# Decoder layer with experts: six of eight tiles' shares added on TensorE, shares laid side by side, gathers held, last scales by a root and a Newton step

## The diff under test

Each row's place number becomes (p * 8 + tile) * 2 + k instead of k * 1024 + tile * 128 + p, so that the 16 shares that partition p needs lie side by side in HBM; a tile's two shares come in one transfer, 2 KB for each partition. For tiles 2 to 7, TensorE puts the residual into a PSUM bank as a product with the identity, and adds each share as a product with a diagonal matrix of the gate weights; VectorE makes the twelve diagonals after the last block, in the place of the first layer's weights. 24 products without use stand ahead of the sums. VectorE keeps the sums of tiles 0 and 1. The scales of the last group come from ScalarE's root, VectorE's reciprocal and one Newton step; VectorE normalises the last tile, ScalarE the others. A gather waits for the transpose of the block four before it, and stands ahead of a scatter where it stood behind one.

```diff
-                nc.gpsimd.iota(rows[:, :, :, D:D + 1].bitcast(I32), pattern=[[router.TOKENS, TOP], [P, TT], [0, 1]], base=n * T,
-                               channel_multiplier=1).then_inc(router.rows_made, 1)
+                nc.gpsimd.iota(rows[:, :, :, D:D + 1].bitcast(I32), pattern=[[1, TOP], [TOP, TT], [0, 1]], base=n * TT * TOP,
+                               channel_multiplier=router.TOKENS // P * TOP).then_inc(router.rows_made, 1)
...
+        LAST = TT - 1
+        IDLE = 24
+        ON_PE = list(range(GT, TT))
...
-        def load_share(queue, k, t):
-            src = shares[k * TOKENS + t * P:k * TOKENS + (t + 1) * P, :]
-            queue.dma_start(share[:, k * TT + t], src).then_inc(share_loaded[t], 16)
+        shares_of = shares.rearrange("(p j) d -> p j d", p=P)
+
+        def load_shares(queue, t):
+            queue.dma_start(share[:, t * TOP:(t + 1) * TOP], shares_of[:, t * TOP:(t + 1) * TOP, :]).then_inc(share_loaded[t], 16)
...
+                if b > EARLY + 1:
+                    pool.wait_ge(x_ps, b - 3)
                 if b >= XB:
-                    pool.wait_ge(x_ps, b - XB + 1)
                     pool.wait_ge(y_stored[(b - XB) % YB], 16 * ((b - XB) // YB + 1))
...
-            for b in range(EARLY, XB):
-                gather(b)
+            gather(EARLY)
+            gather(EARLY + 1)
             scatter(1)
-            scatter(2)
-            gather(XB)
-            for b in range(3, BLOCKS):
+            for b in range(2, BLOCKS):
+                gather(b + EARLY)
                 scatter(b)
-                gather(b + XB - 2)
-            for g in range(GROUPS):
+            for g in range(GROUPS - 1):
...
+            pe.wait_ge(res_loaded, 32)
+            pe.wait_ge(y_made, BLOCKS - 1)
+            for g in range(1, GROUPS - 1):
+                both = hps[:, g - 1, 0:GT * D]
+                nc.tensor.matmul(both, ident[:], of_group(g).rearrange("p t d -> p (t d)"), start=True, stop=False, skip_group_check=True)
+            nc.tensor.matmul(sum_of(LAST - 1), ident[:], at(LAST - 1), start=True, stop=False, skip_group_check=True)
+            pe.wait_ge(y_made, BLOCKS)
+            nc.tensor.matmul(sum_of(LAST), ident[:], at(LAST), start=True, stop=False, skip_group_check=True)
+            idle_products(yps[:, BLOCKS % 2, 0:P], IDLE)
+            pe.wait_ge(diagonals_made, TOP * len(ON_PE))
+            for t in ON_PE:
+                pe.wait_ge(share_loaded[t], 16)
+                for k in range(TOP):
+                    mm = nc.tensor.matmul(sum_of(t), diagonal(k, t), share[:, t * TOP + k], start=False, stop=k == TOP - 1, skip_group_check=True)
+                mm.then_inc(tile_sums, 1)
...
+            act.wait_ge(shared.ident_made, 2)
+            nc.scalar.activation(root[:, 0:1], ident[:, 0:1], ACT.Sqrt).then_inc(root_ready, 1)
...
+                    if t == LAST - GT:
+                        act.wait_ge(var_made, GROUPS)
+                        act.wait_ge(root_ready, 1)
+                        nc.scalar.activation(root[:, group(GROUPS - 1)], var[:, group(GROUPS - 1)], ACT.Sqrt).then_inc(root_made, 1)
+                    if t != LAST:
+                        nc.scalar.activation(at(t), sum_of(t), ACT.Identity, bias=shift[:, t:t + 1],
+                                             scale=rstd[:, t:t + 1]).then_inc(res_made, 1)
...
+            def make_diagonals():
+                ve.wait_ge(w_copied, BLOCKS)
+                for t in ON_PE:
+                    for k in range(TOP):
+                        dve.tensor_scalar(diagonal(k, t), ident[:], router.weight[:, k, t:t + 1], None, ALU.mult).then_inc(diagonals_made, 1)
...
+            def normalise_last():
+                of_last = group(GROUPS - 1)
+                ve.wait_ge(root_made, 1)
+                dve.reciprocal(guess[:], root[:, of_last]).then_inc(root_chain, 1)
+                ve.wait_ge(root_chain, 1)
+                dve.tensor_tensor(guess_var[:], var[:, of_last], guess[:], ALU.mult).then_inc(root_chain, 1)
+                ve.wait_ge(root_chain, 2)
+                dve.scalar_tensor_tensor(out=correction[:], in0=guess_var[:], scalar=-0.5, in1=guess[:], op0=ALU.mult, op1=ALU.mult).then_inc(root_chain, 1)
+                ve.wait_ge(root_chain, 3)
+                dve.scalar_tensor_tensor(out=rstd[:, of_last], in0=correction[:], scalar=1.5, in1=guess[:], op0=ALU.add, op1=ALU.mult).then_inc(root_chain, 1)
+                ve.wait_ge(root_chain, 4)
+                dve.tensor_tensor(shift[:, group(GROUPS - 1)], minus_mean[:, group(GROUPS - 1)], rstd[:, group(GROUPS - 1)],
+                                  ALU.mult).then_inc(rstd_made, 1)
+                dve.tensor_scalar(at(LAST), sum_of(LAST), mv[:, LAST, 0:1], rstd[:, LAST:LAST + 1],
+                                  ALU.subtract, ALU.mult).then_inc(last_made, 1)
```

More of the change, by code:

```diff
@@ L2073, in experts_pass @@
         shift = sb("shift", [P, TT])
+        root = sb("root", [P, TT])
+        guess = sb("guess", [P, GT]); guess_var = sb("guess_var", [P, GT]); correction = sb("correction", [P, GT])
         hps = psum("hps"); yps = psum("yps"); xps = psum("xps", 1); route = psum("route", 1)
@@ L2082, in experts_pass @@
         y_ps = sem("y_ps"); y_made = sem("y_made"); y_stored = [sem(f"y_stored{n}") for n in range(YB)]
+        tile_sums = sem("tile_sums"); diagonals_made = sem("diagonals_made"); last_made = sem("last_made")
+        root_ready = sem("root_ready"); root_made = sem("root_made"); root_chain = sem("root_chain")
         share_loaded = [sem(f"share_loaded{t}") for t in range(TT)]
@@ L2090, in experts_pass, with sum_of, diagonal @@
         group = lambda g: slice(g * GT, (g + 1) * GT)
+        LAST = TT - 1
+        IDLE = 24
+        ON_PE = list(range(GT, TT))
+        def sum_of(t):
+            if t < GT:
+                return at(t)
+            if t == LAST:
+                return yps[:, (BLOCKS - 1) % 2, 0:D]
+            g, n = t // GT, t % GT
+            bank = hps[:, g - 1] if g < GROUPS - 1 else xps[:, 0]
+            return bank[:, n * D:n * D + D]
+        diagonals = W1[:].rearrange("p e k n -> p (e k n)")
+        def diagonal(k, t):
+            j = k * len(ON_PE) + t - GT
+            return diagonals[:, j * P:(j + 1) * P]
         used = [len(range(n, BLOCKS, YB)) for n in range(YB)]
-        def load_share(queue, k, t):
-            src = shares[k * TOKENS + t * P:k * TOKENS + (t + 1) * P, :]
-            queue.dma_start(share[:, k * TT + t], src).then_inc(share_loaded[t], 16)
+        shares_of = shares.rearrange("(p j) d -> p j d", p=P)
+        def load_shares(queue, t):
+            queue.dma_start(share[:, t * TOP:(t + 1) * TOP], shares_of[:, t * TOP:(t + 1) * TOP, :]).then_inc(share_loaded[t], 16)
         @block.sync
@@ L2106, in _ @@
                 sp.wait_ge(y_stored[n], 16 * used[n])
-            for t in range(TT):
-                load_share(sp, 0, t)
+            for t in range(0, TT, 2):
+                load_shares(sp, t)
             for g in range(GROUPS):
-                sp.wait_ge(res_made, (g + 1) * GT)
+                sp.wait_ge(res_made, min((g + 1) * GT, LAST))
+                if g == GROUPS - 1:
+                    sp.wait_ge(last_made, 1)
                 sp.dma_start(outr[:, group(g)], of_group(g)).then_inc(stored, 16)
@@ L2287, in _ @@
                 act.wait_ge(y_stored[n], 16 * used[n])
-            for t in range(TT):
-                load_share(act, 1, t)
+            for t in range(1, TT, 2):
+                load_shares(act, t)
+            act.wait_ge(shared.ident_made, 2)
+            nc.scalar.activation(root[:, 0:1], ident[:, 0:1], ACT.Sqrt).then_inc(root_ready, 1)
             for g in range(GROUPS):
@@ L2293, in _ @@
                 for t in range(TT)[group(g)]:
-                    nc.scalar.activation(at(t), at(t), ACT.Identity, bias=shift[:, t:t + 1],
-                                         scale=rstd[:, t:t + 1]).then_inc(res_made, 1)
+                    if t == LAST - GT:
[5 more added lines that the diff above has]
+                                             scale=rstd[:, t:t + 1]).then_inc(res_made, 1)
         @block.vector
@@ L2348, in _, with add_shares @@
                             EARLY + 3: [lambda: mark(3)], EARLY + 4: [lambda: total(3)], EARLY + 6: [last_element["weights"]]})
[L2351 to L2360, removed]
+            def make_diagonals():
[3 more added lines that the diff above has]
+                        dve.tensor_scalar(diagonal(k, t), ident[:], router.weight[:, k, t:t + 1], None, ALU.mult).then_inc(diagonals_made, 1)
+            def add_shares():
+                for t in range(GT):
+                    ve.wait_ge(share_loaded[t], 16)
+                    for k in range(TOP):
+                        if k:
+                            ve.wait_ge(sums, t * TOP + k)
+                        dve.scalar_tensor_tensor(out=at(t), in0=share[:, t * TOP + k], scalar=router.weight[:, k, t:t + 1],
```

(16 more changed lines are left out.)

## The computation

```python
logits = xf @ gate_w + gate_b
gates, expert_idx = jax.lax.top_k(softmax(logits), 2)
h = relu(einsum('nc,ech->neh', xf, w1) + b1)
expert_out = einsum('neh,ehc->nec', h, w2) + b2
out = sum over the two chosen experts of gate * expert_out
x = layernorm(x + out)        # mean and variance over D = 256, eps 1e-5
```

## Baseline

| what | before |
|---|---|
| median of 3 runs (lowest to highest) | 451.72 us (447.01 to 454.2) |
| the profiled execution's own time | 450.76 us |
| its span, slowest core (core 5) | 449.0 us |
| spans of cores 0 to 7 | 437.6, 434.7, 433.1, 433.7, 446.8, 449.0, 435.6, 447.2 us |
| busy: PE, DVE, ACT, POOL | 383.9, 296.2, 208.7, 161.7 us |
| granted TensorE clock from 422 to 424, 424 to 426, 426 to 428 us | 1.00, 0.88, 0.50 |
| DMA from 428 to 430 us | 267 GB/s |

### Its profile

How to read it: one execution, slowest core, us unless ns; L and a number is a source line. 1 busy time by engine, 2 the same in 40 slices (tenths; PEclk the granted TensorE clock), 3 DMA queues, 4 the chain that set the end, 5 groups by cost and what they waited for, 6 DMA issues and landing times.

```text
span 449.0 us, 9605 instructions; the slowest of 8 cores (433.1 to 449.0 us)
## 1 busy us (share of the span) xinstructions
PE 383.9 (85%) x3366; PEld 312.8 (70%) x3366; DVE 296.2 (66%) x794; ACT 208.7 (46%) x587; POOL 161.7 (36%) x271
## 2 busy tenths in 40 slices
PE   6898988998989999999999999868798498999600
PEld 4576666666877888688867887646788397999500
DVE  1999897986577963978968796984673054333154
ACT  3434434453489764666466665630231233444203
POOL 5110202010035433341554336636357246553302
PEclk9989999998999999999999999999799799999955
DMA  6993080803005702030301039493213102520062
GB/s 153 288 281 144 27 256 2 226 35 93 3 1 156 144 1 95 0 95 3 107 36 49 1 111 307 123 275 105 59 48 92 43 27 76 155 75 28 13 187 93
DMA packets 35054, 45.07 MB, mean 100 GB/s; under 512 B 7516, under 2 KB 29279, under 8 KB 34112
## 3 DMA queue, kind: packets, MB, share of 16 engines
q1 hardware_dynamic: 30880, 36.04, 28.0%
q0 software_dynamic: 2976, 7.38, 5.2%
q10 hardware_dynamic: 1152, 1.05, 0.7%
HBM read 30.79 MB, written 14.58 MB: 101 GB/s over the span
## 4 chain that ended last, share of the span: by engine, by line
PE 62%; DVE 17%; ACT 5%; issue 4%; another core or an unknown queue 4%; DMA 3%; POOL 2%; ACTq 1%; DVEq 0%; POOLq 0%
PE g_ps L68 11%; PE e_hps L68 7%; PE e_yps L68 6%; PE c_ring L1371 6%; PE c_ring L1387 4%; PE c_score L1357 4%; PE c_ring L61 4%; PE c_ring L63 4%; PE c_ring L62 4%; PE g_grp L445 3%; ACT g_diagonal L618 2%; DVE c_top L1596 2%; DVE c_PT L1591 1%; DMA e_share<-expert_shares 1%
## 5 line engine op out<-in xcount | busy, mean ns | idle before, releaser
L1274 POOL TENSOR_SCALAR c_E<-c_E,c_recip 128x256 f32<-128x256 f32 x128 | 60.3, 490 | 76.4 <-DVE c_recip L1602 76.4
L1532 ACT ACTIVATE c_E<-c_score,c_bias 128x256 f32<-128x256 f32 x128 | 58.9, 482 | 3.4 <-DVE c_bias L1598 3.4
L68 PE MATMUL e_yps<-e_w,e_hT 128*128 x184 | 46.0, 396 | 5.6 <-ACT e_hT L2262 5.6
L68 PE MATMUL e_hps<-e_xbT,e_w_of_block 128*128 128x128 f32 x368 | 48.0, 286 | 2.3 <-DVE e_w_of_block L2312 1.8
L68 PEld LDWEIGHTS e_hps<-e_xbT,e_w_of_block 128*128 128x128 f32 x368 | 45.7, 202 | 2.6 <-ACT e_xbT L2252 2.0
L1371 PE MATMUL c_ring<-s_ident,c_E 128*128 128x128 f32 x256 | 40.2, 283 | 5.5 <-POOL c_E L1274 2.8
L2262 ACT ACTIVATE e_hT<-e_hps,e_b_cols 128x128 f32<-128x128 f32 x92 | 26.2, 368 | 40.1 <-PE e_hps L68 28.4
L2323 DVE TENSOR_TENSOR e_y_sb<-e_yps,e_b_rows 128x256 f32<-128x256 f32 x23 | 9.8, 424 | 50.5 <-PE e_yps L68 40.5
L68 PEld LDWEIGHTS e_yps<-e_w,e_hT 128*128 128x128 f32 x184 | 35.0, 200 | 10.5 <-issue 6.3
L1371 PEld LDWEIGHTS c_ring<-s_ident,c_E 128*128 128x128 f32 x256 | 27.5, 142 | 16.8 <-issue 7.4
L1596 DVE TENSOR_REDUCE c_top<-c_score 128x4 f32<-128x1024 f32 x32 | 38.9, 1214 | 0.2 <-PE c_score L1357 0.2
(11 more groups left out here) (266 smaller groups left out, 985.5 us busy)
## 6 DMA issues: line engine op xcount, KB each, us to landing
e_w<-in_L_ffn_w_dram SPq DMA_DIRECT2D x16, 512.0 KB, 7.0
cross_values<-g_staged SPq DMA_DIRECT2D x3, 1024.0 KB, 4.7
dispatched_rows<-s_unfilled SPq DMA_DIRECT2D x1, 3036.0 KB, 21.9
c_V<-cross_values SPq DMA_DIRECT2D x2, 1024.0 KB, 6.4
g_x_in<-in_x_dram SPq DMA_DIRECT2D x4, 256.0 KB, 8.0
g_contexts<-in_ctx_dram SPq DMA_DIRECT2D x4, 256.0 KB, 7.0
c_w_values<-in_L_xattn_w_kv_dram SPq DMA_DIRECT2D x2, 512.0 KB, 9.2
c_c_in<-in_ctx_dram SPq DMA_DIRECT2D x4, 256.0 KB, 5.2
```

The lines of the kernel that those rows point to most:

```text
L68: return nc.tensor.matmul(out, w, m, start=first, stop=last, skip_group_check=True)
L1274: ins = nc.gpsimd.tensor_scalar(e, e, recip[:, p % 4, j, tt:tt + 1], 1.0, ALU.mult, ALU.mult)
L1532: ins = nc.scalar.activation(E[:, p % 4, j, tt, :], score[:, 2 * (p % 2) + j, tt, :], ACT.Exp, bias=bias[:, p % 4, j, tt:tt + 1], scale=SCALE,
```

## Expected

The prediction took VectorE to bound the kernel's end once the shares had come. Its terms, -5.0 for adds, -1.0 for transfers and +0.7, summed to -5.3 us, giving 446 us, range 438.5 to 450.

## On the chip

About level: a run takes 0.49% less time than it did.

The changed kernel takes 448.06 us (median of 21 runs, 444.81 to 480.22), the kernel before 450.39 us (21 runs, 447.01 to 459.7). The ratio is 0.9951, with a 95% interval of 0.993 to 0.9971: 2.2 us or 0.5% faster. The profiled execution took 445.97 us, and its slowest core 444.2 us.

What follows compares the result with a forecast made beforehand.

Steps and rivals of the forecast that it cites:

- The adds: End of the kernel: twelve adds leave VectorE, 3 x 1.66 = 5.0 us, all of it on the path.
- The products: TensorE's twelve products at the end: 2.6 us at full clock, mostly hidden, only the last 0.4 us shows.
- The clock: TensorE's clock during the end's products, in doubt: 0.4 us shows at full clock, perhaps 1.5 us at half clock.
- The transfers: Share loads at the end: eight double-size issues in place of sixteen land the last share about 1 us sooner.
- The root, the Newton step and the split last pair: Last scales and normalisation: cost about what the power and two activations (1.09 us) did.
- The gathers and the stall: Middle: gathers' order hardly changes; the 6.87 us stall from 346.39 mostly stays, one chance in four it shrinks, bringing 438 us.

## Afterwards

### Why the prediction was right, and where it was not

Foretold were 446 us, between 438.5 and 450 us, with 5.3 us gained at the end of the kernel. The time came to 448.06 us against 450.39 us, by the ratio of 0.9951 a gain of 2.2 us. The direction and the range held, and so did the mechanism that carries the forecast, adds taken off VectorE where it was the bound. The size was too large: the term of the adds was too big, the term of the transfers had the wrong sign, and a shorter close was missed.

**The main cause of the gain** is that VectorE no longer makes the sums of six tiles. It was the bound behind the shares' landing, and a group of two tiles cost it 2.65 us with its four adds and costs 1.33 us without (both read from runs in which it never waits: the kernel before with only the share layout changed, and the changed kernel with half of TensorE's products). Three groups make 4.0 us. With the sums on TensorE, the idle products and the new last scales, and nothing changed in layout or gathers, the kernel took 0.9924 of the time before (0.9894 to 0.9954), not to be told from the whole change (0.9942 on the same chip). That run does not part the sums from the last scales; the traces do, with 4.0 us for the one and 0.3 us for the other.

**The adds** were put at 5.0 us, three groups of 1.66 us busy time. They are worth 4.0 us, as they had covered gaps between VectorE's small dependent steps. (One of the twelve, at 432.96 in the kernel before, also ran ahead of the last wait for shares, outside the 10.5 us that the forecast counted.) Busy time overstated the term by 1.0 us.

**The products** were put at 0.22 us each at full clock, from a row that shows eight in 1.74 us. That was misread: a float32 product leaves two records here (the twelve products of shares are 24 records), so the eight were four, and the twelve took 5.6 us, not 2.6. It did little harm, since most of them run while VectorE sums its own two tiles and takes its statistics: with six of the twelve left out, the stretch from the first add to the last normalisation fell only from 9.81 to 9.34 us, so the 0.4 us foretold for the path was right for the wrong reason.

**The clock** was left in doubt, between 0.4 us at full and 1.5 us at half clock. The 24 idle products decide it in the trace: without them the granted clock was 0.50 when the shares came, and the stretch from the first add to the last normalisation took 11.97 us instead of 9.81, twice the 1.1 us foretold between the two clocks. In the whole time it did not show: that kernel took 449.24 us (4 runs) where the kernel before took 451.38. On the slowest core of the profile they held it at 1.00. Where the shares came very late, they did not always: in a second profile of the changed kernel, on a core whose shares were 5.9 us on the way, the clock was 0.59 from 424 to 426.

**The transfers**, eight of double size in place of sixteen, were to bring 1.0 us by landing the last share sooner. This step failed in its sign. The last share does come sooner (on core 5 the loads' traffic ends some 8 us after the first issue instead of 10), but the end no longer waits for the last share; it waits for the first tiles, VectorE for tile 0 and, on the slowest core's chain, TensorE for tile 2. The first add comes 4.4 us after the first load issue instead of 3.0. With each tile split over both queues, so that the first did not travel beside the second, it came after 3.6 us: 0.8 us of the delay go with tiles 0 and 1 travelling side by side, the rest is open. The waits between the groups, 1.0 us in all, went away in exchange. The kernel with the layout alone changed took 1.0033 of the time before (0.9999 to 1.0067), and undoing the layout in the changed kernel left its end, from the first load issue on, as long as it was, 17.3 against 17.4 us. The Trainium skill, in "DMA: Bandwidth & Descriptors", section Bandwidth, has the rule to batch transfers to 1 MiB or more for at least three quarters of the peak. The throughput of the trace agrees with its direction, though both sizes (128 and 256 KB) are far below 1 MiB: 399 GB/s between 431 and 433 us on core 5, where the best 2 us of that core in the kernel before moved 339. For the first tile, which the end waits for, the measured arrival goes the other way.

**The root, the Newton step and the split last pair** were put at no gain. From the end of the last variance to the end of the last normalisation the kernel before took 2.2 us (442.59 to 444.76) and the changed one 1.9 us (439.20 to 441.12).

**Missed altogether**: from the last normalisation to the end of the span 4.26 us became 3.13 us, on every core. At the very end SyncE waits for TensorE's queue, 1.9 us before and 0.7 us after on the slowest core. Four products without use, put some 3 us ahead of the end of the kernel before, did not bring it (4.28 us), nor did the layout alone (4.26 us); the kernel with the sums and last scales alone has it (3.12 us). Which part of these does it is open.

**The gathers and the stall.** The gathers' new order was to change hardly anything, and the stall near 350 was to stay mostly. The first was read rightly from the code: but for the eighth block's gather, which moves from ahead of the second scatter to behind it, the sequence of gathers and scatters is the one of before, so no gather stands ahead of a scatter that it followed. Both held: ScalarE still stands for some 7 us near 350, and the changed kernel with the old order of gathers took 0.9935 of the time before (0.9896 to 0.9974). One thing points the other way. The longest stretch of the eight cores from the gather of block 5 to the last scatter is 84.6 to 85.8 us in the six profiles with the new order, and 85.2 to 88.7 us in the five with the old one (medians 84.8 and 85.7). With one execution each and so small a difference in the code this shows no gain, but about 1 us on the slowest core is possible.

The parts read in the traces add up: -4.0 for the adds, +0.5 for the products, -1.0 for the waits between groups, -0.3 for the last scales, +1.4 for the late first tile and -1.1 at the close make -4.5 us. The timed gain is 2.2 us, its interval ends at 3.2 us, and a second timing of the same kernel gave 0.58% or 2.6 us (0.26% to 0.9%). Why some 1.3 to 2.3 us do not reach the time of the slowest core is open. How much is missing is itself uncertain: at the second timing the two medians, 449.71 and 445.79 us, lie 3.9 us apart. The stalls in the blocks, of 78 to 89 us for what takes 74 us without a stall, differ by more than that from core to core and run to run, and so does the arrival of the first tile: in the second profile one core waited 5.1 us for it, another 4.0. That either hides the gain was not tested.

### What to carry to other kernels

Busy time of the operations removed was an upper bound here (5.0 us busy, 4.0 us gained): compare the pitch of a group with and without them, in a run where the engine never waits. Before widening transfers, ask whether the consumer waits for the first piece or for the last; here the gain of the last was paid with the first. When work moves to an idle TensorE, look at the granted clock when it starts: the idle products that held it were worth 2.2 us of the end in the traces here, though the few timed runs did not show it. Read its duration per product and not per record.

### What was not expected of the hardware

The granted clock has a third value. Windows of 2 us on core 3 of the changed kernel (us, PE busy, PEld, DVE, ACT and POOL busy with counts, PEclk, DMA share, GB/s):

```profile
372.00:374.00 2.00, 2.00 (x19) 2.00 (x18) 1.12 (x2) 0.38 (x1) 0.77 (x2) 0.93 0.30 76
374.00:376.00 2.00, 2.00 (x10) 1.61 (x9) 0.00 (x0) 1.14 (x4) 1.43 (x2) 0.81 0.10 35
376.00:378.00 2.00, 2.00 (x17) 2.00 (x16) 1.12 (x2) 0.38 (x1) 0.51 (x1) 0.81 0.22 68
378.00:380.00 2.00, 2.00 (x11) 1.80 (x11) 0.00 (x0) 1.14 (x4) 1.64 (x2) 0.88 0.20 70
```

The same stretch on core 3 of the kernel before:

```profile
374.00:376.00 2.00, 2.00 (x14) 1.82 (x13) 0.24 (x1) 1.14 (x4) 1.73 (x2) 1.00 0.11 33
376.00:378.00 2.00, 2.00 (x19) 1.92 (x18) 1.12 (x2) 0.38 (x1) 0.71 (x2) 1.00 0.28 74
```

It is 0.81 between 374 and 378 on cores 0 to 3 alike, in the midst of dense products; the blocks took 74.9 to 75.8 us there, against 73.8 us in the kernel before. Five of the eight profiles of kernels with sums on TensorE show it, always on the die without stalls (cores 0 to 3 on one chip, cores 4 to 7 on another); those with half the products, with the changed kernel's old gathers and without idle products do not, nor, in this stretch, do the three with the sums on VectorE. Five of eight beside none of three can be chance, so that the sums on TensorE bring it is not shown. Early in the kernel, from 20 to 22 us, it is 0.81 on a whole die in eight of the eleven profiles, also in that of the kernel before with only the share layout changed (cores 4 to 7). In the stretch near 374 it fell on the slowest core in no profile, so there it cost the metric nothing. The Trainium skill, in "TensorE: Matmul & The Clock Gate", section "Seeing it yourself", tells of a peak-current limiter that takes a whole die to 13/16 of the clock; the value, 0.81, agrees with the trace, and so does the whole die in the changed kernel's profile. In others it was a pair of cores: cores 6 and 7 alone near 374 with the old layout, and cores 4 and 5 alone, for most of the time from 14 to 174 us, in the profile with the four late products, where core 5 was the slowest (453.7 us). What brings it on near 374 is open.
